# Two graph layers on one core: pipelined batch statistics, y kept in HBM, turned row products, dense groups ahead of the edge groups

### What is the reference?

```python
neigh = segment_sum(h[src], dst, N)
x = (1 + eps) * h + neigh
x = relu(x @ W1 + b1) @ W2 + b2                      # this is y
x = (x - mean(x)) * rsqrt(var(x) + 1e-5) * gamma + beta
x = layernorm(h + (h + relu(x)))                     # x1
# three relational layers, relu after the first two:
#   h_l = mean over (dst, relation) of h[src] @ w_rel  +  h @ w_root + bias
out = layernorm(x1 + h_3)
```

### What was edited?

1. Statistics: no rounds. In step k TensorE does W2 for group k-2, W1 for k-1 and the turning of k. ScalarE copies y out of PSUM (`y_kept`), VectorE's statistics read that copy, and y is stored to HBM in place of the hidden activations. The one-hot tiles are spread over 75 steps.
2. Batch normalisation acts on turned y, as one ScalarE activation with a scale and a bias for each partition; y then goes to rows by four transposes. `rows_out`, the bf16 bias splits and the scaled W2 are gone.
3. The last root product and the destinations' root product are one 512-column matmul, a ScalarE bias activation and four transposes.
4. All 11 dense-only groups come right behind the statistics, ahead of the edge groups.
5. Edge groups are skewed: the next source group is turned and copied while the present one is in work.

```diff
-            def rows_out(dest, lhs, w, bias, p):
-
-                if bias is not None:
-                    mm(dest[0:p, :], pick3[:, 0:p], bias[:, :], start=True, stop=False, skip_group_check=True)
+            def turn_back(dest, cols, p):
                 for j in range(4):
-                    ins = mm(dest[0:p, j * P:(j + 1) * P], lhs[:, j * p:(j + 1) * p], w[:, :], start=bias is None,
-                             stop=True, skip_group_check=True)
+                    ins = pe.transpose(dest[0:p, j * P:(j + 1) * P], cols[:, j * p:(j + 1) * p], ident[:, :])
                 return ins
...
+            def stat_step(k):
+                n = k - 2
+                if n >= 0:
+                    u, w = n % SU, 4 * stat_rows(*COUNTED[n])
+                    pe.wait_ge(st_relu, n + 1)
+                    mm(bank[2 * u][:, 0:w], w2[:, :], aT[u][:, 0:w], start=True, stop=True).then_inc(st_y, 1)
+                n = k - 1
+                if 0 <= n < COUNT_ALL:
+                    u, w = n % SU, 4 * stat_rows(*COUNTED[n])
+                    pe.wait_ge(st_copied, n + 1)
...
+                    mm(bank[2 * u + 1][:, 0:w], w1[:, :], xT[u][:, 0:w], start=True, stop=True).then_inc(st_hid, 1)
...
+                    turn(bank[2 * u], x_in[n % XB], stat_rows(kind, g)).then_inc(st_turned, 1)
...
             def root_2(stage, i, us):
                 for u, p in us:
                     pe.wait_ge(S["r1_relu"], nth("r1_relu", stage, i, u))
-                    rows_out(bank[2 * u], xT[u], root[2], bias3[3], p).then_inc(S["r2_ready"], 1)
+                    mm(bank[2 * u][:, 0:4 * p], root[2][:, :], xT[u][:, 0:4 * p], start=True, stop=True).then_inc(S["r2_made"], 1)
+
+            def root_2_rows(stage, i, us):
+                for u, p in us:
+                    pe.wait_ge(S["r2_copied"], nth("r2_copied", stage, i, u))
+                    turn_back(bank[2 * u + 1], xT[u], p).then_inc(S["r2_ready"], 1)
...
+            turn_src(0)
+            for g in range(GE):
...
+                turn_back(bank[2 * u], aT[u], P).then_inc(S["y_ready"], 1)
+                pe.wait_ge(src_copied, g + 1)
...
+                mm(bank[2 * v + 1][:, :], w1[:, :], xT[v][:, :], start=True, stop=True).then_inc(src_hid, 1)
+                if g + 1 < GE:
+                    turn_src(g + 1)
+                pe.wait_ge(src_relu, g + 1)
+                mm(bank[2 * v][:, :], w2[:, :], aT[v][:, :], start=True, stop=True).then_inc(src_y, 1)
+                pe.wait_ge(src_normal, g + 1)
+                turn_back(bank[2 * v], xT[v], P).then_inc(S["y_ready"], 1)
```

On ScalarE:

```diff
+            def y_relu(stage, i, us):
+                for u, p in us:
+                    rows = (aT[u] if stage == "dense" else y_mix[u])[:, 0:4 * p]
+                    act.wait_ge(S[f"loaded{u}"], at(f"loaded{u}", stage, 32 * (i + 1)))
+                    normal(rows, rows).then_inc(S["y_relu"], 1)
...
                     d = l * STEPS + s
+                    y_relu("mix", *dense_at(d))
                     copy_slots(l, group[0])
...
                     r1_relu(d - 1)
                     root_std("mix", "var_ready", "std_ready", *dense_at(d), 0)
+                    second_bias(d - 1)
                     if len(group) > 1:
                         next_rows(l, group[1])
```

More of the change, by code:

```diff
@@ L81 @@
 COUNTED = [("node", g) for g in range(GD)] + [("base", g) for g in range(GE)] + [("sum", g) for g in range(GE)]
-ROUNDS = [COUNTED[i:i + SU] for i in range(0, len(COUNTED), SU)]
-FREE_ROUNDS = (GD + GE) // SU
-EARLY_ROUNDS = 14
+FREE_STEPS = GD + GE
+EARLY_STEPS = 45
 LEAD = GE
 QUART = TS // 4
[L87 to L91, removed]
+HOT_STEPS = 75
+TABLE_STEP = HOT_STEPS + 2
+assert ROWS == BLOCK and BLOCKS <= P
+assert EARLY_STEPS < TABLE_STEP < FREE_STEPS <= EARLY_STEPS + SU * GE + 4
 assert PE_FULL * TE == E and REST * T + GD_FULL * ROWS == N and HALF <= P and DENSE_ONLY > 0
@@ L194, in build @@
         rootb = [sb(f"rootb{l}", [P, 1]) for l in range(L)]
[L195 to L198, removed]
+        col_v = sb("col_v", [P, 3])
         srci = sb("srci", [P, TE], I32)
@@ L323, in build @@
         per_group = {
+            "y_relu": ["dense"],
             "y_ready": ["edge", "dense"],
@@ L329, in build @@
             "x1_turned": ["dense"], "x1_copied": ["dense"], "r0_ready": ["dense"], "r0_relu": ["dense"],
-            "r1_ready": ["dense"], "r1_relu": ["dense"], "r2_ready": ["dense"],
+            "r1_ready": ["dense"], "r1_relu": ["dense"],
+            "r2_made": ["dense"], "r2_copied": ["dense"], "r2_ready": ["dense"],
             "v2_ready": ["dense"], "v2_stats": ["dense"], "out_ready": ["dense"],
         }
-        size = dict(edge=2 * GE, dense=DENSE_ONLY, mix=MIXED, fin=GE)
+        size = dict(dense=DENSE_ONLY, edge=2 * GE, mix=MIXED, fin=GE)
         def in_turn(stages):
@@ L354, in build @@
         for u in range(U):
-            plan[f"loaded{u}"] = [("edge", 16 * uses("edge", u) * (1 + is_dst(u))), ("dense", 32 * uses("dense", u)),
+            plan[f"loaded{u}"] = [("dense", 32 * uses("dense", u)), ("edge", 16 * uses("edge", u) * (1 + is_dst(u))),
                                   ("mix", 32 * uses("mix", u))]
-            plan[f"stored{u}"] = [("edge", 16 * uses("edge", u) * is_dst(u)), ("dense", 16 * uses("dense", u))]
+            plan[f"stored{u}"] = [("dense", 16 * uses("dense", u)), ("edge", 16 * uses("edge", u) * is_dst(u))]
             plan[f"x1_loaded{u}"] = [("fin", 16 * per_buffer(GE, U, u))]
@@ L416, in build @@
         base_out = [sem(f"base_out{h}") for h in range(2)]
-        pre_turned, pre_copied, pre_rows = (sem("pre_" + k) for k in ("turned", "copied", "rows"))
+        pre_turned, pre_copied, pre_made, pre_biased, pre_rows = (
+            sem("pre_" + k) for k in ("turned", "copied", "made", "biased", "rows"))
         next_w = sem("next_weights")
@@ L481, in _ @@
             dve.memset(const[:, 0:1], EPS / 4)
[L482 to L489, removed]
+            step(dve.memset(const[:, 1:2], EPS), "consts")
             hotv = hot.rearrange("p (r t) -> p r t", t=TE)
@@ L646, in agg_group @@
                 return agg[:, g * W:(g + 1) * W]
[L648 to L670, removed]
@@ new lines, in prepare @@
+            def prepare(n):
+                kind, g = COUNTED[n]
+                if kind == "node":
+                    return
+                b, rows = n % XB, x_in[n % XB]
+                late = last[:, g * T:(g + 1) * T].unsqueeze(2).to_broadcast([P, T, D])
+                dve.wait_ge(st_in[b], 16 * nth_use(n, XB))
+                if kind == "sum":
+                    stt(rows[:, :], rows[:, :], eps1[:, 0:1], agg_group(g), ALU.mult, ALU.add).then_inc(st_mask, 1)
+                    dve.wait_ge(st_mask, g + 1)
+                rv = rows[:, :].rearrange("p (t d) -> p t d", d=D)
+                tt(rv, rv, late, ALU.mult).then_inc(st_x0, 1)
@@ new lines, in stat_step @@
+            def stat_step(k):
+                if k < COUNT_ALL:
+                    prepare(k)
+                for t in hot_tiles(k):
+                    if t >= 4:
+                        dve.wait_ge(hot_used, t - 3)
+                    ts(hot_hi[t % 4][:, :], iota_hi[:, :], block_hi[:, t:t + 1], None, ALU.is_equal)
+                    ts(hot_lo[t % 4], iota_lo[:, :], block_lo[:, t:t + 1], None, ALU.is_equal).then_inc(hot_made, 1)
+                n = k - 2
+                if n >= 0:
+                    dve.wait_ge(st_kept, n + 1)
+                    dve.bn_stats(ybn[:, n * 6:(n + 1) * 6],
+                                 y_kept[n % SU][:, 0:4 * stat_rows(*COUNTED[n])]).then_inc(st_done, 1)
@@ L703, in table @@
                 step(ins, "table_ready")
-            for r in range(EARLY_ROUNDS):
-                stat_round(r)
+            for k in range(EARLY_STEPS):
+                stat_step(k)
+            k = EARLY_STEPS
             for g in range(GE):
                 neighbours(g)
[L709 to L714, removed]
+                for _ in range(SU):
+                    if k == TABLE_STEP:
+                        table()
+                    if k < FREE_STEPS:
+                        stat_step(k)
+                        k += 1
+            for k in range(k, FREE_STEPS):
+                stat_step(k)
             dve.wait_ge(summed, TE)
@@ L744, in _ @@
             add_carry("neigh", vr[2])
-            for r in range(FREE_ROUNDS, len(ROUNDS)):
-                stat_round(r)
+            for k in range(FREE_STEPS, COUNT_ALL + 2):
+                stat_step(k)
             dve.wait_ge(st_done, COUNT_ALL)
@@ L850, in edge @@
                 dve.tensor_copy(wide[b][:, :, D:WD], rec[:, g * T:(g + 1) * T, :]).then_inc(wide_ready, 1)
-            dve.wait_ge(tab_out, 16 * 2)
-            for g in range(GE):
-                edge(g)
-            for u in (0, 2):
-                dve.wait_ge(S[f"stored{u}"], at(f"stored{u}", "edge", 16 + 16 * uses("edge", u)))
-            dve.wait_ge(S["x1_ready"], at("x1_ready", "edge", 2 * GE))
```

(166 more changed lines are left out.)

180 lines of the change are left out of this document (71 added, 109 removed).

### Where does the old version spend its time?

One profiled execution on the slowest core, in us unless ns is written; L12 is line 12 of the kernel. 1 busy time (PEld: TensorE's weight loads), 2 busy tenths in 40 slices (PEclk: granted clock), 3 DMA queues, 4 the chain that ended last, 5 costly groups with the idle time before them and its releaser, 6 DMA issues.

```text
span 4382.7 us, 33451 instructions
## 1 busy us (share of the span) xinstructions
PE 1986.2 (45%) x7516; PEld 1351.1 (31%) x7615; DVE 1875.4 (43%) x6697; ACT 674.9 (15%) x1283; POOL 2418.3 (55%) x2387
## 2 busy tenths in 40 slices
PE   0212986224745534656534456663344666244100
PEld 0101433002333323444323344442233555233100
DVE  8201664012466644333355533344562334355642
ACT  0000332002311101222111122221111112011000
POOL 8774056772046641555456566646646664655476
PEclk9655998556766666666667656666675656667555
DMA  4222444101223343233322222232221222111110
GB/s 140 64 67 61 160 157 157 26 8 43 100 94 108 98 151 114 81 91 90 84 76 78 61 76 89 95 93 75 68 64 53 72 74 77 44 48 48 50 47 25
DMA packets 277882, 351.68 MB, mean 80 GB/s; under 512 B 115423, under 2 KB 124862, under 8 KB 277054
## 3 DMA queue, kind: packets, MB, share of 16 engines
q1 hardware_dynamic: 153906, 211.73, 14.9%
q10 hardware_dynamic: 48524, 88.23, 5.9%
q0 software_dynamic: 75264, 49.58, 5.6%
HBM read 216.89 MB, written 153.90 MB: 85 GB/s over the span
## 4 chain that ended last, share of the span: by engine, by line
another core or an unknown queue 33%; DVE 19%; PE 19%; issue 18%; POOL 5%; ACT 4%; DMA 1%; ACTq 1%; SPq 0%; POOLq 0%; DVEq 0%
POOL out_dram L1382 4%; PE bank L1777 4%; PE bank L1615 3%; DVE st L794 3%; PE bank L1635 3%; DVE vr L960 2%; PE bank L1646 2%; PE bank L1607 2%; DVE vr L819 1%; PE bank L1640 1%; DVE vr L835 1%; PE bank L1707 1%; PE bank L1702 1%; DVE vr L822 1%
## 5 line engine op out<-in xcount | busy, mean ns | idle before, releaser
L1355 POOL DMA_INDIRECT wide<-dst_rows,lidx x744 | 759.4, 1021 | 594.4 <-DMA wide<-slot_rows 322.8
L1367 POOL DMA_INDIRECT gath<-msg_rows,addr_i x600 | 609.0, 1015 | 456.0 <-issue 215.3
L1319 POOL DMA_INDIRECT slot_rows<-wide,addr_i x200 | 206.5, 1033 | 338.8 <-DVE wide L850 282.4
L670 DVE BATCH_NORM_STATS2 ybn<-bank 128x6 f32<-128x512 f32 x148 | 102.8, 697 | 549.6 <-remote 247.9
L1707 PE MATMUL bank<-aT,root 128*128 128x512 f32 (+1 forms) x196 | 138.9, 805 | 405.9 <-ACT aT L1516 282.2
L944 DVE TENSOR_TENSOR ring_d<-bank,inv 128x256 f32<-128x256 f32 x186 | 78.3, 424 | 570.6 <-remote 339.8
L1777 PE MATMUL bank<-rel_w,aT 65*128 x744 | 229.4, 405 | 153.9 <-ACT xT L1487 130.8
L1635 PE MATMUL bank<-xT,w 128*128 128x512 f32 (+1 forms) x296 | 187.5, 766 | 198.2 <-issue 155.4
L1382 POOL DMA_INDIRECT out_dram<-vr,last_i x200 | 206.1, 1030 | 126.4 <-DVE vr L822 65.8
L835 DVE SCALAR_TENSOR_TENSOR vr<-bank,xr 128x512 f32<-128x512 f32 (+1 forms) x148 | 101.5, 688 | 359.1 <-remote 196.4
L1607 PE MATMUL bank<-ident,vr 128*128 128x128 f32 (+1 forms) x392 | 92.8, 381 | 327.0 <-DVE vr L822 291.5
(11 more groups left out here) (279 smaller groups left out, 4407.1 us busy)
## 6 DMA issues: line engine op xcount, KB each, us to landing
xr<-in_x_dram SPq DMA_DIRECT2D x101, 256.0 KB
node_hid<-aT ACTq DMA_DIRECT2D x97, 256.0 KB
wide<-slot_rows SPq DMA_DIRECT2D x93, 256.0 KB
msg_rows<-ring_d SPq DMA_DIRECT2D x93, 256.0 KB
xr<-node_hid SPq DMA_DIRECT2D x87, 256.0 KB
out_dram<-orow SPq DMA_DIRECT2D x87, 256.0 KB
slot_rows<-ring_s ACTq DMA_DIRECT2D x62, 256.0 KB
dst_rows<-agg SPq DMA_DIRECT2D x50, 256.0 KB
```

Of the source, the lines that this page charges most:

```text
L1319: pool.indirect_dma_start(out=slot_rows[0][:, :], out_offset=bass.IndirectOffsetOnAxis(ap=addr_i[:, g * T + k:g * T + k + 1], axis=0), in_ ...
L1355: pool.indirect_dma_start(out=wide_flat[b][:, k * D:(k + 1) * D], out_offset=None, in_=dst_rows[l][:, :], in_offset=bass.IndirectOffsetOnA ...
L1367: pool.indirect_dma_start(out=gath[b][:, k * D:(k + 1) * D], out_offset=None, in_=msg_rows[:, :], in_offset=bass.IndirectOffsetOnAxis(ap=a ...
```

### How fast was the old version?

| | |
|---|---|
| median of 3 runs | 4399.84 us (4382.44 to 4402.85) |
| profiled execution's own time | 4384.43 us |
| its span, mean granted TensorE clock | 4382.7 us, 0.656 |
| TensorE matmul busy | 1986.2 us (45%), 7516 instructions |
| TensorE weight load busy | 1351.1 us (31%), 7615 |
| VectorE busy | 1875.4 us (43%), 6697 |
| ScalarE busy | 674.9 us (15%), 1283 |
| GpSimd busy | 2418.3 us (55%), 2387 |
| chain that ended last | unknown queue 33%, VectorE 19%, TensorE 19%, issue 18%, GpSimd 5%, ScalarE 4% |

### What was expected?

The prediction saw no single bound for the kernel. Its terms, -35 for statistics, -45 for edge groups, +10 for dense groups and +25 for the mixed stage, sum to -45 us: 4355 us, between 4270 and 4440 us.

### Did it help?

Slower: a run takes 2.2% more time than it did.

The kernel after takes 4484.42 us (median of 10 runs, 4463.83 to 4503.02) against 4393.12 us for the kernel before in the same comparison (10 runs, 4368.32 to 4402.89). The ratio is 1.0216, with a 95% interval of 1.0188 to 1.0245: slower by 91 us. The profiled execution's span is 4495.1 us against 4382.7 us.

The account below looks back on a forecast made before the run.

Parts of the forecast that it names:

- Statistics, forecast -35 us: In the statistics over the nodes, pipelining the groups wins 25 us in the last stretch and some 10 us between.
- Edge groups, forecast -45 us: In the edge groups, turning the next source group early takes most of GpSimd's 2.26 us gap: 45 us less.
- Dense-only groups moved, forecast +10 us: Dense groups change place: their first round no longer overlaps the last scatters, each has two more activations, 10 us more.
- Mixed stage, forecast +25 us: In 87 dense groups, y's product gets shorter but the last root product's chain longer: 0.3 us more each, 25 us.
- the way to the other side: 87 mixed steps: added ScalarE work and TensorE's wait for it cost 1.3 us each, 113 us, giving 4443 us; slower 0.25.

### Why was the prediction wrong?

The forecast was 4355 us, 45 us faster; 4484.42 us were measured, 91 us slower than before. The main cause is the last root product in the mixed stage. It became a matmul, a bias on ScalarE and four transposes, and the transposes stood in TensorE's order ahead of the turning of the next slot group. With only those transposes moved behind that turning in the slot steps, and no work taken away, the kernel takes 4354.32 us, 130 us less. With only this product put back in its old form, its bias left out, it takes 4351.37 us. With only this product changed in the kernel before, it takes 4571.35 us, 179 us more than that kernel.

The step of the prediction that failed is the price of this chain in the mixed stage, 0.3 us a group, 25 us in all: it took the chain's length for its cost and gave nothing to what stands behind its wait. The runs showed 4.4 us for a usual step with slot groups and 162.5 us for the 48 of them.

Point by point:

- Statistics, forecast -35 us: right in kind. They end 25.1 us earlier, the moments give 6 us more. The gain lies where it was seen, in the last stretch, where TensorE's busy share rose from 70% to 82% and its clock from 0.77 to 1.00. There the last 27 groups of 148 take 78.8 us in place of 114.3 us, but the 121st group came 10.4 us later than before, so part of the gain was lost ahead of it. In the early stretch TensorE was at 50 of 50 us before and after. The size is uncertain: the kernel with the later transposes, whose program is the same in this stage, ended it at 1204.9 us in its profiled execution, where the kernel after did at 1191.2 us.
- Edge groups, forecast -45 us: wrong. This step took GpSimd's idle 2.26 us in a group of 12.68 us as removable by turning the next source group early, and the scatters, 10.4 us a group, as the only limit left. The scatters take 313.5 us from first to last, as against 313.9 us. The gap did nearly close, to 1.1 us or less, between 16 of 24 pairs of groups, but between the other 8 it became 2.9 to 9.3 us. TensorE waits for the load of the next source rows 20 times, 79.0 us in all; that load is issued behind a store that needs VectorE's rows. But it waits 2.5 to 5.2 us in the short intervals as well as in the long ones, so these waits alone don't explain the loss. What goes with the long gaps is VectorE waiting for its own results, 1.8 to 6.0 us at a time and 27.2 us in sum, where before there was none, in the 15 us ahead of 6 of the 8. Neither the load nor these waits were tried, so the cause stays open.
- Dense-only groups moved, forecast +10 us: edge, dense and key work together are 17.1 us longer. As the span of the scatters is 0.4 us shorter, the 17 us lie outside it, in the dense-only groups and the work on the slot keys. The direction is right and the size within 8 us.
- Mixed stage, forecast +25 us, and 113 us as the way to the other side: measured +125.1 us. Its slot steps, 16 in each of three layers, in which GpSimd gathers rows for the slot groups, took 162.5 us more; its summing steps took 54.0 us less; what lies ahead of its first step took 16.6 us more. The forecast had the mechanism in sight, a wait for ScalarE inside TensorE's order, and priced it by the length of its operations: 0.3 us a group, 1.3 us at worst. The price was the place. The profile showed ScalarE idle for 15.50 us ahead of one activation, with its operand long there by the modelled end of the matmul. That should have been read as a risk for every handover from TensorE while gathers run. A handover is the semaphore that tells another engine of a result. In the mixed stage before, 489 of TensorE's handovers can be matched with work that ended in a burst of gathers by its rows; 253 of them came over 1.5 us late, against 16 of 235 outside the bursts. The product's handover to ScalarE fell there, and behind it stood the turning that lets the next gathers start. So after ScalarE's release came the activation, then the eight register loads with the four transposes beside them, then the turning, before the load could leave: 4.88 us where 0.74 us were. GpSimd started 8.34 us after the release in place of 4.13 us, and a slot step grew from 27.0 to 31.4 us, less at the ends of layers.
- That the 113 us of that other side come near the 125.1 us is in part luck. It spread 1.3 us evenly over 87 steps; measured are 3.4 us more for each of 48 slot steps and 1.4 us less for each of 39 summing steps. Its 4443 us also lay outside the range given, which ended at 4440 us.
- The summing steps, for which nothing was forecast, became 54.0 us shorter. The last root product did not do it: with it alone put back the summing steps take 1052.1 us, as against 1052.7 us in the kernel after and 1106.7 us before, and in its new form alone in the kernel before it made them 34 us longer. Which of the other changes did it was not tried.
- TensorE's shorter work was not worth what its rows said, since the step was bound by the round from gathers to turning to load to gathers. GpSimd issues 16 gathers in about 21 us; the rest of a step is the gap.

### What carries over to other kernels?

When an engine's queue is in order, ask of each new wait not only what it waits for but what stands behind it. Here a wait for another engine that was harmless by its length stood ahead of the one operation that frees a buffer for the next transfers; moving four transposes, and with them the wait, behind that operation was worth 130 us of 4484. And take the arrival of a result from the semaphore and from the engine that waits for it, not from the end that the profile draws for a matmul.

### What did the runs show of the hardware?

While GpSimd issues indirect gathers, many results of TensorE reach the other engines late. In the kernel before, a run of TensorE work was shown as done by 3493.65 us: the second half of the slot products, y's product, the root matmul and a turning. The semaphores of the second half, of y's product, of the root matmul and of the turning came at 3499.64, 3499.74, 3499.79 and 3499.85 us, 2.2 to 2.4 us after the last gather of the burst ended at 3497.47 us. In the kernel after, the matmul shown as ending at 3604.94 us was reported at 3617.05 us, 2.35 us after the last gather ended.

It is no strict rule. Each recorded update of a TensorE semaphore in the mixed stage of the kernel before was matched with the operation that ended last before it (many updates are missing from the record). Of the 489 whose operation ended in a burst of gathers 253 came over 1.5 us late, and of the 235 others 16. Of these 269 late ones 110 came while gathers were still being issued: the first half of the slot products in the example above ended at 3485.24 us by its rows and was reported at 3492.52 us, in the middle of the burst. In the kernel after the counts are 207 of 428 and 13 of 299. Of ScalarE's semaphores none was late in either kernel; of VectorE's, for work that ended in a burst, 1 of 752 before and 16 of 649 after.

The granted clock doesn't explain the 12 us. It was 1.00 (2.4 GHz) while the matmul ran and fell to 0.50 (1.2 GHz) at 3608.6 us, 3.7 us after the last row of TensorE. A product of 512 columns, two matmuls in the trace, takes 1.02 us at the one (L1718 in the kernel after) and 1.91 us at the other (L1702 at 3489.56 us in the kernel before). The windows view of the kernel after:

```profile
3605.00:3609.00 4.00, 0.00 (x0) 0.00 (x0) 0.00 (x0) 0.00 (x0) 3.09 (x4) 0.95 0.03 5
...
3609.00:3617.00 8.00, 0.00 (x0) 0.00 (x0) 2.09 (x5) 0.00 (x0) 4.49 (x5) 0.50 0.12 37
```

For these 12 us TensorE shows nothing at all, while GpSimd issues its last gathers and the DMA engines are at 3% and 12%. The wait is listed as "remote", since the profile ties the late semaphore to no operation that ended just before it. The Trainium skill, "Perfetto Trace Analysis", section "Summary: the profiler window per engine type", states that TensorE's recorded end is an estimate and that the time to pass on a semaphore is not in the window; by that, the trace agrees so far that the late arrival doesn't show on TensorE's own rows. What makes them late, a stall of the matmuls or of their semaphores, stays open: the experiments here changed what stood behind the wait, and not the wait.
